# Column sums of a full attention made for two heads together every eight slots, with a ring of sixteen exponential tiles

## The chip, the cores and the metric

The kernel runs on one core of one Trainium2 chip. The metric is device time in microseconds (us) for one launch, lower is better. Engines are named as the profile names them: PE (TensorE matmuls), PEld (its weight loads), DVE (VectorE), ACT (ScalarE), POOL (GpSimd), SP (the engine that issues DMAs).

## What is computed

The input `x` has 8 sequences of 512 tokens with 128 features. Four layers follow one another, each added to `x`: a causal attention with 16 heads, a gated feed-forward layer, a second attention, and the feed-forward layer again. The second attention is the one that matters here:

```python
scores = softmax(q @ k.T * scale)                 # full: 16 heads, 512 x 512, float32
entropy = -sum(scores * log(clip(scores, 1e-8)))  # per query
max_attn = scores.max(-1)
influence = scores.sum(axis=-2)                   # per key: a sum over the queries
importance = -entropy.mean(heads) * 0.4 + max_attn.mean(heads) * 0.3 + influence.mean(heads) * 0.3
idx = top_k(importance, 51)                       # the heavy tokens
```

The 51 heavy tokens and 64 compressed ones are then the keys of a small attention. `influence` is the column sum of the full attention's probabilities.

## The kernel before

Work is written out by hand as **slots**. Each engine runs one loop over slots `g`, and its instructions for a slot stand in program order. Semaphores tie the engines together. Sequence `b` starts 64 slots after sequence `b-1` and takes some 290 slots, so the stages of up to five sequences overlap. A sequence's own slot number is `a`. Work that falls into the same slot has the same `a` modulo 64; that remainder is called the **phase** below.

The full attention of the second layer runs through `a` = 96 to 159, one tile of 128 queries by 512 keys in each slot: head 0 tile 0, head 0 tile 1, and so on (4 tiles to a head, 16 heads, 64 tiles to a sequence, 512 in all). For tile `n`:

- PE makes the scores one slot ahead (`full_scores`, L1223, one matmul of 48 rows by 512 columns) into one of three PSUM banks; it waits until the bank's last reader, tile `n-3`'s entropy on DVE (L955), is done.
- DVE takes the row maxima (L1045), ACT makes the exponentials into the SBUF tile `E[n % NE]` with their row sums (L811) and the logarithm of the sum (L814), POOL makes a threshold (L680), and a slot later DVE makes the entropy sum from scores and exponentials (L955), which frees the bank. After a head's last tile DVE inverts the row sums (L1058).
- PE makes the head's column sums (`influence`, L1231) one slot after that: for each of the 4 query tiles a matmul with one column of weights (the inverted row sums) and the 512 exponentials streamed, in float32. Each fills one row of the bank `INFL`, at partitions 0, 32, 64 and 96, so the four stand beside one another in the array. A float32 matmul is two instructions, so a call is 8. All heads add up in the same bank; ACT copies it out at `a` = 162 (L878).
- `NE` is 8: two heads of exponentials. ACT waits for the column sums of a head before its tiles are written again (`s_bi`).

In PE's slot the order is: the scores of the next tile; the sequence's own work of this slot (projections, feed-forward matmuls, transposes, small attention); `influence`; then the causal scores of the first attention (L1159 to L1164 in phases 0 to 23, L1181 to L1185 in phases 32 to 55), the small attention's first scores (L1265, phases 56 to 63) and the weighted sums (L1199). The causal scores are read by DVE (L916) and ACT (L798) in the next slot, the small scores by DVE (L923).

`influence` is called in every fourth slot: head `h` at `a` = 101 + 4`h`, which is the phases 37, 41, 45, ... round to 33, all of them 1 modulo 4.

Of the kernel before, what the change touches and what calls it, by code (L numbers as in the profile page):

```python
# [9 lines left out]
BF16 = mybir.dt.bfloat16  # L10
# [3 lines left out]
P = 128  # L14
# [8 lines left out]
def hybrid_block(nc, x, w_qkv, b_qkv, w_out, b_out, wq_b, wk_b, wv_b, wo_b, w_gate, w_up, w_down, out):  # L23
    B, T, D = x.shape
    H, HD = 16, D // 16
    NT = T // P
# [12 lines left out]
    AL = 4  # L39
# [13 lines left out]
    with ExitStack() as ctx:  # L53
        def sb(name, shape, dt=F32):
            return ctx.enter_context(nc.sbuf_tensor(name, shape, dt))
# [14 lines left out]
        group = sb("group", [P, NT, L])  # L70
        neghalf = sb("neghalf", [P, NT])
        eps = sb("eps", [P, NT])
        setup = sb("setup", [P, 8 * T])
        wload = setup[:, 0:4 * P].rearrange("p (i d) -> p i d", i=4)
        wfp = setup[:, 4 * P:4 * P + 9 * P].rearrange("p (i d) -> p i d", i=3)
        wint = setup[:, 13 * P:22 * P].bitcast(I32).rearrange("p (i d) -> p i d", i=3)
# [64 lines left out]
        wt = sb("wt", [P, 2, NT, H])  # L141
        kw = sb("kw", [P, 2, NT, P])
        ncl = sb("ncl", [P, 2, NT, H])
        nln = sb("nln", [P, 2, NT, H])
        wrep = sb("wrep", [P, NT, P])
        den = sb("den", [P, L])
        rden = sb("rden", [P, L])
        vden = sb("vden", [L, H])
        vrden = sb("vrden", [L, H])
        NE = 8  # L150
        E = setup[:, :].rearrange("p (n t) -> p n t", n=NE)
        alibi = setup[0:1, 22 * P:].bitcast(BF16).rearrange("p (a t) -> p a t", a=AL + 1)
        junk = sb("junk", [P, T])
        nmB = [sb(f"nmB{s}", [P, H, NT]) for s in range(2)]
        Z = [sb(f"Z{s}", [P, H, NT]) for s in range(2)]
# [8 lines left out]
        infl = sb("infl", [P, T])  # L164
        imp = sb("imp", [P, NT])
        diag = sb("diag", [P, NT, P])
        hits = sb("hits", [P, NT, T + P])
        alibi_i = hits[0:1, :, :].rearrange("p a t -> p (a t)")[:, 0:AL * T].bitcast(I32).rearrange(
            "p (a t) -> p a t", a=AL)
        cnt = sb("cnt", [P, 3, NT])  # L170
# [245 lines left out]
        NMAIN = NT * H  # L416
# [139 lines left out]
        with nc.Block() as block:  # L556
# [345 lines left out]
            def _(dve):  # L902
# [80 lines left out]
                def count_ranks(b):  # L983
                    dve.wait_ge(s_full[7], turn[7]["row", b] + 1)
                    row = bank[7]
                    for t in range(NT):

                        dve.tensor_scalar(hits[:, t, t * P:T], row[:, t * P:T], imp[:, t:t + 1], None, ALU.is_gt,
                                          ALU.add, accum_out=cnt[:, 0, t:t + 1])
                        if t:  # L990
                            dve.tensor_scalar(hits[:, t, 0:t * P], row[:, 0:t * P], imp[:, t:t + 1], None, ALU.is_ge,
                                              ALU.add, accum_out=cnt[:, 2, t:t + 1])
                        else:
                            dve.memset(cnt[:, 2, 0:1], 0.0)
                        last = dve.scalar_tensor_tensor(out=hits[:, t, T:T + P], in0=row[:, t * P:(t + 1) * P],
                                                        scalar=imp[:, t:t + 1], in1=tri[:, :], op0=ALU.is_equal,
                                                        op1=ALU.mult, accum_out=cnt[:, 1, t:t + 1])
                    last.then_inc(s_free[7], 1)
                    dve.wait_ge(s_free[7], turn[7]["row", b] + 1)
                    dve.tensor_tensor(rank2[:, :], cnt[:, 0, :], cnt[:, 1, :], ALU.add).then_inc(s_cnt, 1)  # L1000
                    dve.wait_ge(s_cnt, 2 * b + 1)
                    dve.tensor_tensor(rank[:, :], rank2[:, :], cnt[:, 2, :], ALU.add).then_inc(s_cnt, 1)
                    dve.wait_ge(s_cnt, 2 * b + 2)
                    for t in range(NT):
                        last = dve.tensor_scalar(sel[:, t, :], iota_f[:, :], rank[:, t:t + 1], None, ALU.is_equal)
                    last.then_inc(s_sel, 1)
# [32 lines left out]
                for g in range(SLOTS + 1):  # L1039
                    now = own_slots(g)  # L1040
                    m = main_tile(g)
                    if m:
                        mb, h, t, n = m
# [11 lines left out]
                    if before and before[2] == NT - 1:  # L1055
                        mb, h, t, n = before
                        dve.wait_ge(s_be, n + 1)
                        dve.reciprocal(rz[mb % 2][:, h, :], Z[mb % 2][:, h, :]).then_inc(s_brz, 1)  # L1058
                    for b, a in now:
# [26 lines left out]
                        if a == P_V + 1:  # L1086
                            dve.wait_ge(s_vw, b + 1)
                            for t in range(NT):
                                last = dve.tensor_tensor(
                                    vA[:, t, :, 0:HD],  # L1090
                                    bank[5][:, t * P:(t + 1) * P].rearrange("p (h d) -> p h d", d=HD),
                                    bv[:, :].rearrange("p (h d) -> p h d", d=HD), ALU.add)
# [40 lines left out]
            def _(pe):  # L1133
# [92 lines left out]
                def influence(mb, h):  # L1226
                    if h == 0 and mb:
                        pe.wait_ge(s_icp, mb)
                    pe.wait_ge(s_brz, H * mb + h + 1)
                    for t in range(NT):  # L1230
                        last = pe.matmul(INFL[QROWS * t:QROWS * t + 1, :], rz[mb % 2][:, h, t:t + 1],  # L1231
                                         E[:, (NT * h + t) % NE, :], start=(h == 0), stop=(h == H - 1))
                    last.then_inc(s_bi, 1)
# [55 lines left out]
                for g in range(SLOTS):  # L1289
# [5 lines left out]
                    for b, a in now:  # L1295
# [40 lines left out]
                        for c in range(2):  # L1336
# [3 lines left out]
                            if a == C_NT[c]:  # L1340
                                claim(7, "norm", c, b)
                                pe.wait_ge(s_nrm, b + 1)
                                for t in range(NT):
                                    last = pe.transpose(bank[7][0:H, t * P:(t + 1) * P], nrm[:, c, t, :], identf[:, :])
                                last.then_inc(s_full[7], 1)
                        if a == C_WT:
                            claim(7, "wt", b)
                            pe.wait_ge(s_wn, 2 * (b + 1))
                            for c in range(2):
                                for t in range(NT):  # L1350
                                    at = (c * NT + t) * H
                                    last = pe.matmul(bank[7][:, at:at + H], ew[:, c, t * P:(t + 1) * P],
                                                     identf[0:H, 0:H], start=True, stop=True)
# [47 lines left out]
                            project_out(1, b, wqb[:, 3, :])  # L1401

                    n = g - FIRST - M_AT - INFL_LAG
                    if n >= 0 and n % NT == 0 and n // NMAIN < B:
                        influence(n // NMAIN, n % NMAIN // NT)

                    for b, a in now:
                        for u in range(3 * H):
# [38 lines left out]
```

## Time and profile before

| | |
|---|---|
| median of 3 runs | 1942.5 us (1940.46 to 1942.92) |
| profiled execution, its time | 1941.34 us |
| its span, first to last instruction | 1939.2 us |
| full attention's tiles run | from 244.9 us to about 1794 us |
| granted TensorE clock, mean | 0.687 of 2.4 GHz |
| PE / DVE / ACT / POOL busy | 79% / 63% / 52% / 20% |

The profile is one execution. A matmul's end is modelled, so "busy" for PE is a loose number; where work stands on PE is better read from starts. A granted clock of 0.5 in a stretch is 1.2 GHz and 1.0 is 2.4 GHz.

### The profile page before, as it was taken

The numbers are of one execution on the slowest core, as the hardware profiler recorded it, in microseconds if no ns is written. First come the engines' busy times: TensorE is split into PE (matmuls) and PEld (weight loads), VectorE is DVE, ScalarE is ACT, GpSimd is POOL, SyncE is SP. The second block draws the span as 40 slices with busy tenths as digits, with TensorE's granted clock in tenths as the row PEclk, the third lists the DMA queues.
The fourth block names the chain that finished last, engine by engine and source line by source line (L and its number), as shares of the span: only waits on it lengthen the run. The fifth ranks groups of instructions, "written<-read, shape, count | busy, mean of one in ns | idle before, by whom it ended". The sixth has DMA issues, their size and how long they took to land.

```text
span 1939.2 us, 26667 instructions
## 1 busy us (share of the span) xinstructions
PE 1524.0 (79%) x8717; PEld 690.2 (36%) x8717; DVE 1224.2 (63%) x3259; ACT 1006.8 (52%) x2542; POOL 385.6 (20%) x900
## 2 busy tenths in 40 slices
PE   1687787878788888898889888788888878678655
PEld 1333443343344343353334343344334332321312
DVE  1503568866976577756876587757786667787211
ACT  1052276466556655656556655665565757546122
POOL 3110311320133011410133022310221012110100
PEclk9555588667766677668667786777666867665555
DMA  2110111121012110112012110221011002100000
GB/s 59 31 36 17 44 52 17 37 60 23 19 41 60 23 22 14 47 44 44 3 49 52 23 24 12 73 36 27 13 35 34 12 8 49 28 13 12 15 10 6
DMA packets 65626, 59.28 MB, mean 31 GB/s; under 512 B 11936, under 2 KB 63184, under 8 KB 65488
## 3 DMA queue, kind: packets, MB, share of 16 engines
q1 hardware_dynamic: 65488, 57.58, 13.3%
q8 instruction: 69, 1.13, 0.3%
q14 instruction: 69, 0.57, 0.1%
HBM read 39.10 MB, written 18.27 MB: 30 GB/s over the span
## 4 chain that ended last, share of the span: by engine, by line
PE 50%; DVE 23%; ACT 13%; issue 6%; POOL 5%; DMA 1%; ACTq 0%; SPq 0%; POOLq 0%; DVEq 0%
PE bank L1231 7%; PE bank L1271 7%; DVE nm L916 6%; DVE junk L955 5%; ACT setup L811 4%; PE bank L1223 4%; PE bank L1199 3%; PE bank L1254 3%; PE bank L1181 3%; PE bank L1159 3%; ACT pT L798 3%; DVE nmB L1045 3%; POOL xn L652 3%; DVE nm L923 2%; PE bank L1390 2%
## 5 line engine op out<-in xcount | busy, mean ns | idle before, releaser
L811 ACT ACTIVATE setup<-bank,nmB 128x512 f32<-128x512 f32 x512 | 350.3, 684 | 291.7 <-DVE nmB L1045 291.6
L955 DVE SCALAR_TENSOR_TENSOR junk<-bank,thr,setup 128x512 f32<-128x512 f32 x512 | 379.4, 741 | 84.8 <-POOL thr L680 81.5
L1045 DVE TENSOR_REDUCE nmB<-bank 128x1 f32<-128x512 f32 x512 | 351.2, 686 | 97.5 <-PE bank L1223 97.0
L1223 PE MATMUL bank<-k_stacks,q_stacks 48*128 48x512 bf16 x512 | 248.6, 487 | 135.5 <-DVE junk L955 133.1
L680 POOL TENSOR_TENSOR thr<-lnZ,nmB 128x1 f32<-128x1 f32 x512 | 96.5, 189 | 1223.5 <-ACT lnZ L814 1223.2
L916 DVE TENSOR_REDUCE nm<-bank 128x1 f32<-128x512 f32 (+3 forms) x512 | 223.7, 483 | 141.4 <-PE bank L1164 138.8
L798 ACT ACTIVATE pT<-bank 128x512 f32<-128x512 f32 (+1 forms) x384 | 184.1, 520 | 174.4 <-PE bank L1185 172.1
L1159 PE MATMUL bank<-k_stacks,q_stacks 52*128 52x512 bf16 (+3 forms) x512 | 177.1, 393 | 38.7 <-DMA k_stacks<-part_dram 17.7
L1231 PE MATMUL bank<-setup,rz 128*1 128x512 f32 x1024 | 196.6, 852 | 0.0
L1181 PE MATMUL bank<-q_stacks,k_stacks 55*128 55x384 bf16 (+3 forms) x512 | 159.2, 359 | 38.3 <-ACT pT L798 32.8
L1223 PEld LDWEIGHTS bank<-k_stacks,q_stacks 48*128 48x128 bf16 x512 | 49.5, 97 | 321.7 <-DVE junk L955 247.4
L1159 PEld LDWEIGHTS bank<-k_stacks,q_stacks 52*128 52x128 bf16 x512 | 54.5, 107 | 189.0 <-issue 121.8
L893 ACT ACTIVATE p<-bank 115x512 f32<-115x512 f32 x128 | 75.3, 588 | 87.3 <-PE bank L1390 87.0
L1199 PE MATMUL bank<-pT,vA 128*9 128x512 f32 (+3 forms) x1024 | 115.0, 554 | 1.0 <-ACT pT L798 1.0
L1162 PE MATMUL bank<-maskr,maskw 64*128 64x64 bf16 x512 | 114.6, 232 | 0.0
L1390 PE MATMUL bank<-s_stacks,kcst 51*115 51x512 bf16 x128 | 75.5, 590 | 49.4 <-ACT p L893 19.5
L814 ACT ACTIVATE lnZ<-Z 128x1 f32<-128x1 f32 x512 | 103.9, 203 | 16.2
L1164 PE MATMUL bank<-maskr,maskw 64*128 64x64 bf16 x512 | 109.0, 219 | 0.0
L1271 PE MATMUL bank<-xnT,wuT 128*128 128x512 f32 x96 | 81.8, 947 | 31.6 <-DVE gated L949 30.3
L1181 PEld LDWEIGHTS bank<-q_stacks,k_stacks 55*128 55x128 bf16 x512 | 52.7, 103 | 145.4 <-issue 81.5
L1183 PE MATMUL bank<-maskr,maskw 64*128 64x64 bf16 x512 | 104.2, 218 | 0.0
L811 ACT ACTIVATION_READ_ACCUMULATOR setup<-bank,nmB 128x1 f32 x512 | 102.2, 200 | 0.0
(193 smaller groups left out, 2437.4 us busy)
## 6 DMA issues: line engine op xcount, KB each, us to landing
part_dram<-part SPq DMA_DIRECT2D x16, 768.0 KB, 3.2
q_stacks<-part_dram SPq DMA_DIRECT2D x192, 64.0 KB
k_stacks<-part_dram SPq DMA_DIRECT2D x192, 64.0 KB
s_stacks<-part_dram SPq DMA_DIRECT2D x48, 128.0 KB
x<-in_L_attn_a_x_dram SPq DMA_DIRECT2D x8, 256.0 KB, 3.2
x_dram<-x SPq DMA_DIRECT2D x8, 256.0 KB, 2.2
x<-x_dram SPq DMA_DIRECT2D x8, 256.0 KB, 2.9
out_dram<-x SPq DMA_DIRECT2D x8, 256.0 KB, 2.2
```

The lines of the kernel that those rows point to most:

```text
L798: act.activation(pT[h % HPQ][:, c * T:c * T + WIDTH[c]], bank[3 + u % 2][:, 0:WIDTH[c]], ACT.Exp).then_inc(s_free[3 + u % 2], 1)
L811: act.activation(E[:, n % NE, :], RING[n % RN][:, :], ACT.Exp, bias=nmB[mb % 2][:, h, t:t + 1], accum_out=Z[mb % 2][:, h, t:t + 1]).then_i ...
L916: last = dve.tensor_reduce(nm[0][:, t, h:h + 1], bank[k][:, at:at + (t + 1) * P], AX_X, ALU.max, negate=True)
L955: dve.scalar_tensor_tensor(out=junk[:, :], in0=RING[n % RN][:, :], scalar=thr[mb % 2][:, h, t:t + 1], in1=E[:, n % NE, :], op0=ALU.max, op ...
L1045: dve.tensor_reduce(nmB[mb % 2][:, h, t:t + 1], RING[n % RN][:, :], AX_X, ALU.max, negate=True).then_inc(s_bm, 1)
L1159: pe.matmul(bank[k][:, at:at + (t + 1) * P], qst[0][0:A_SC, h, t * P:(t + 1) * P], kst[0][0:A_SC, h, 0:(t + 1) * P], start=True, stop=True)
L1162: pe.matmul(bank[k][:, at + t * P:at + t * P + HF], maskw[:, 2, :], maskr[:, 2, :], start=False, stop=True, skip_group_check=True)
L1181: pe.matmul(bank[k][:, at:at + w], kst[0][0:A_MX, h, j * P:(j + 1) * P], qst[0][0:A_MX, h, j * P:T], start=True, stop=True)
L1199: last = pe.matmul(bank[5][QROWS * j:QROWS * j + HD + 1, k * P:T], vA[:, k, HPQ * g + j, :], pT[j][:, c * T + at:c * T + at + T - k * P], ...
L1223: pe.matmul(RING[n % RN][:, :], qst[1][0:B_SC, h, t * P:(t + 1) * P], kst[1][0:B_SC, h, :], start=True, stop=True).then_inc(s_bs, 1)
L1231: last = pe.matmul(INFL[QROWS * t:QROWS * t + 1, :], rz[mb % 2][:, h, t:t + 1], E[:, (NT * h + t) % NE, :], start=(h == 0), stop=(h == H - 1))
L1271: pe.matmul(bank[7][:, :], w, xnT[u][:, :], start=True, stop=True).then_inc(s_full[7], 1)
```

## The change

`influence` is called for two heads in a row, in every eighth slot. The pair's slot is that in which its second head was made before; its first head comes four slots later than before. The exponentials of 16 tiles are kept instead of 8. To have the room, the Ln of the norms is written over its input, the rank counting's scratch is 512 wide instead of 640 and borrows `infl` for one of its outputs.

```diff
-        setup = sb("setup", [P, 8 * T])
+        setup = sb("setup", [P, 16 * T])
...
-        nln = sb("nln", [P, 2, NT, H])
+        nln = ncl
...
-        NE = 8
+        NE = 16
         E = setup[:, :].rearrange("p (n t) -> p n t", n=NE)
-        alibi = setup[0:1, 22 * P:].bitcast(BF16).rearrange("p (a t) -> p a t", a=AL + 1)
+        alibi = setup[0:1, 22 * P:32 * P].bitcast(BF16).rearrange("p (a t) -> p a t", a=AL + 1)
...
-        hits = sb("hits", [P, NT, T + P])
+        hits = sb("hits", [P, NT, T])
...
-                        last = dve.scalar_tensor_tensor(out=hits[:, t, T:T + P], in0=row[:, t * P:(t + 1) * P],
+                        last = dve.scalar_tensor_tensor(out=infl[:, t * P:(t + 1) * P], in0=row[:, t * P:(t + 1) * P],
...
                     n = g - FIRST - M_AT - INFL_LAG
-                    if n >= 0 and n % NT == 0 and n // NMAIN < B:
-                        influence(n // NMAIN, n % NMAIN // NT)
+                    if n >= 0 and n % (2 * NT) == NT and n // NMAIN < B:
+
+                        for h in range(n % NMAIN // NT - 1, n % NMAIN // NT + 1):
+                            influence(n // NMAIN, h)
```

So the calls in phases 5, 13, 21, 29, 37, 45, 53 and 61 go away, and those in phases 1, 9, 17, 25, 33, 41, 49 and 57 are doubled.

## Rows read from the trace of the kernel before

**Rows 1.** The page, busy time of each engine over the span.

```profile
PE 1524.0 (79%) x8717; PEld 690.2 (36%) x8717; DVE 1224.2 (63%) x3259; ACT 1006.8 (52%) x2542; POOL 385.6 (20%) x900
```

**Rows 2.** The page, the chain that ended last, by engine and by line.

```profile
PE 50%; DVE 23%; ACT 13%; issue 6%; POOL 5%; DMA 1%; ACTq 0%; SPq 0%; POOLq 0%; DVEq 0%
PE bank L1231 7%; PE bank L1271 7%; DVE nm L916 6%; DVE junk L955 5%; ACT setup L811 4%; PE bank L1223 4%; PE bank L1199 3%; PE bank L1254 3%; PE bank L1181 3%; PE bank L1159 3%; ACT pT L798 3%; DVE nmB L1045 3%; POOL xn L652 3%; DVE nm L923 2%; PE bank L1390 2%
```

**Rows 3.** Groups of instructions: busy us, mean ns | idle before them, releaser.

```profile
L955 DVE SCALAR_TENSOR_TENSOR junk<-bank,thr,setup 128x512 f32<-128x512 f32 x512 | 379.4, 741 | 84.8 <-POOL thr L680 81.5
L1223 PE MATMUL bank<-k_stacks,q_stacks 48*128 48x512 bf16 x512 | 248.6, 487 | 135.5 <-DVE junk L955 133.1
L1231 PE MATMUL bank<-setup,rz 128*1 128x512 f32 x1024 | 196.6, 852 | 0.0
```

**Rows 4.** Windows: stretch, its us, busy us of PE, PEld, DVE, ACT, POOL, clock.

```profile
822.00:1038.00 216.00, 183.75 (x1088) 83.95 (x1088) 151.47 (x406) 124.27 (x313) 46.42 (x107) 0.70 0.15 33
1797.00:1939.00 142.00, 79.20 (x264) 35.74 (x256) 27.81 (x86) 28.42 (x42) 11.95 (x16) 0.54 0.04 9
```

**Rows 5.** Timeline of PE around one call at 2.4 GHz: start, us.

```profile
914.34 0.39 PE L1223 MATMUL bank<-k_stacks,q_stacks 48*128 48x512 bf16 x1
914.65 1.04 PE L1231 MATMUL bank<-setup,rz 128*1 128x512 f32 x8
915.62 0.59 PE L1265 MATMUL bank<-kcst,s_stacks 48*128 48x115 bf16 x8
```

**Rows 6.** Timeline of PE around one call at 1.2 GHz, phases 55 to 58 of the last sequence.

```profile
1720.89 0.61 PE L1223 MATMUL bank<-k_stacks,q_stacks 48*128 48x512 bf16 x1
...
1723.31 0.60 PE L1223 MATMUL bank<-k_stacks,q_stacks 48*128 48x512 bf16 x1 [0.16 <-DVE junk L955]
1723.84 1.89 PE L1231 MATMUL bank<-setup,rz 128*1 128x512 f32 x8
1725.66 0.95 PE L1265 MATMUL bank<-kcst,s_stacks 48*128 48x115 bf16 x8
1726.41 0.63 PE L1223 MATMUL bank<-k_stacks,q_stacks 48*128 48x512 bf16 x1
```

**Rows 7.** Timeline of PE, two matmuls of different lines in a row without L1231.

```profile
904.61 0.39 PE L1223 MATMUL bank<-k_stacks,q_stacks 48*128 48x512 bf16 x1
904.63 0.38 PE L1181 MATMUL bank<-q_stacks,k_stacks 55*128 55x512 bf16 x1
```

**Rows 8.** Chain in order of time, 829 to 1038 us: first, middle, last L1231 piece.

```profile
830.56 1.67 PE bank L1231 x8
...
897.51 0.97 PE bank L1231 x8
...
1008.72 1.82 PE bank L1231 x8
```

**Rows 9.** Timeline, readers that had waited for PE after a call: [idle before].

```profile
849.79 0.69 DVE L1045 TENSOR_REDUCE nmB<-bank 128x1 f32<-128x512 f32 x1 [1.87 <-PE bank L1223]
...
882.74 0.60 ACT L798 ACTIVATE pT<-bank 128x512 f32<-128x512 f32 x1 [0.57 <-PE bank L1185]
...
930.64 0.64 DVE L923 TENSOR_REDUCE nm<-bank 128x4 f32<-128x460 f32 x1 [1.89 <-PE bank L1265]
...
983.67 0.42 DVE L916 TENSOR_REDUCE nm<-bank 128x1 f32<-128x256 f32 x1 [0.86 <-PE bank L1164]
...
1011.21 0.69 DVE L916 TENSOR_REDUCE nm<-bank 128x1 f32<-128x512 f32 x1 [1.06 <-PE bank L1164]
```

**Rows 10.** Windows: a call's own stretch and one right behind it, clock seventh.

```profile
941.90:943.80 1.90, 1.90 (x10) 0.14 (x10) 0.51 (x1) 1.62 (x5) 0.16 (x2) 0.50 0.00 0
944.70:947.70 3.00, 3.00 (x17) 1.19 (x16) 2.92 (x9) 2.09 (x5) 0.22 (x1) 1.00 0.00 0
```

**Rows 11.** The waits, 244 to 1797 us: who for whom, total us, times, longest.

```profile
PEld bank L1223 <- DVE junk L955: 247.4, 212, 6.2
ACT setup L811 <- DVE nmB L1045: 291.6, 193, 6.8
```

## The prediction

> **What bounds the kernel now.** I read the page first. PE is the busiest engine, 79% of the span, DVE has 63% [rows 1]. Half of the chain that ended last lies on PE and a quarter on DVE [rows 2]: two engines that hand the path to one another, neither saturated. The column sums, L1231, hold 7% of the chain, some 136 us, out of 196.6 us that they are busy [rows 2, 3]. So about 7 tenths of them lie on the path and 3 tenths are hidden. Then the windows: in the steady stretch of one sequence, 216 us for 64 slots (3.4 us a slot), PE is busy for 184 and DVE for 151 us, at a mean granted clock of 0.70 [rows 4]. The change touches only the stretch in which full attention tiles run, up to 1797 us; the 142 us behind it [rows 4] and the first 245 us have no such call.
>
> The waits tell what the path looks like in between: the weight load for the next scores waits 247 us for DVE's entropy, 212 times, and ACT's exponential 292 us for DVE's maximum [rows 11]. In a slot without much matmul work the loop PE, DVE, ACT, POOL, DVE sets the pace and PE waits; in a slot with much of it PE sets the pace and DVE waits. A matmul that is moved from one slot to another four slots away is therefore not neutral: where it leaves, DVE's own work may have been just behind it, and where it comes, PE is already late.
>
> **What one call costs.** At the upper clock the matmul before a call starts at 914.34, the call at 914.65, the next matmul behind it at 915.62 [rows 5]: 0.31 us in, 0.97 us through. At the lower clock it is 1723.31, 1723.84, 1725.66: 0.53 in, 1.82 through [rows 6]. Halving the clock doubles whatever is streaming and leaves the rest. So 1.82 - 0.97 = 0.85 us of a call is streaming at 2.4 GHz (1.70 at 1.2 GHz), and 0.97 - 0.85 = 0.12 us is fixed, in which nothing streams behind it. Likewise 0.22 of the 0.31 us is the scores' own streaming and 0.09 us is fixed. That the fixed parts belong to the switch between kinds of matmul is seen where scores are followed by causal scores: 904.61 and 904.63, 0.02 us apart [rows 7].
>
> **What the change takes off PE.** 64 of 128 calls are joined to another, and each loses at most 0.12 + 0.09 = 0.21 us: 64 x 0.21 = 13 us of PE's time, less where the call stood behind a projection or transpose, since the switch to the 48- and 52-row matmuls then stays. By the Trainium skill, "TensorEngine Tiling (Array Packing)", section Key Properties, a change of the tiling mode drains the array; the trace agrees with 0.12 and 0.09 us. Taken alone that rule would give 1941 - 13 = 1928 us.
>
> **What it moves.** The rest of a call, 0.85 or 1.70 us, is not removed but moved from phases 5 modulo 8 to phases 1 modulo 8. I price both sides along the chain.
>
> *The stretch of 829 to 1038 us* (one round of 16 phases with calls) has eleven pieces of L1231 on the chain, the first, a middle and the last in [rows 8]. Six are calls that will be doubled: 1.67 (phase 33), 1.81 (41), 0.97 (49), 1.81 (1), 1.82 (9), 1.77 (17). A second body lengthens this path by each piece less its fixed 0.12: 9.85 - 0.72 = 9.1 us. Five are calls that go: phases 37, 45, 61, 13 and 21, together 8.1 us. But a path shortens only until the next one takes over, and that is told by how long the engine that reads PE next had been idle for PE [rows 9]. Phase 37: 1.87 idle, above the call's 1.70, so all of it, 1.8 with the entry. Phase 45: ACT idle 0.57. Phase 61: 1.89, all. Phase 13: 0.86, and 0.1 before the next reduction. Phase 21: 1.06. Sum 1.8 + 0.6 + 1.9 + 1.0 + 1.1 = 6.4 us. The calls in phases 5, 29 and 53 are off the chain and give nothing. Net for one sequence: 9.1 - 6.4 = +2.7 us.
>
> *Counted in the same way over all calls*: 48 of the 64 doubled ones are on the chain, with 75.5 us of pieces; less 48 x 0.12 that is +69.7 us. Of the 64 that go, 38 are on the chain with 64.4 us, and the readers' idle time behind them lets 45.4 us through. Net +24 us.
>
> *A place where it can be seen by eye.* In the last sequence the slots of phases 56 and on take 1723.31 - 1720.89 = 2.42 us without a call and 1726.41 - 1723.31 = 3.10 us with one [rows 6]. A call of 1.82 us costs 0.68 there, since PE had idle time to give. Two calls four slots apart cost 2 x 0.68; a pair costs 0.68 + 1.70. Joining them costs 1.0 us net where one might expect a gain of 0.2.
>
> **What is not shown by these rows.** The 16 doubled calls off the chain (phase 57 in seven sequences, most of phase 25) have some cover: a second body costs between nothing and 16 x 0.85 to 1.70 = 14 to 27 us. The waits behind them are of the order of a body, so I take 3 us.
>
> The clock: the granted clock is 0.50 during a call and 1.00 right behind it, after a stretch in which PE had no idle time [rows 10]. A second body that begins then streams in 0.85 us instead of 1.70. If all did: 69.7 - 48 x 0.85 = 29 us off. On the other side half of the places where a call had filled PE's time are gone (37 and 61, for example, that are cold themselves), and where the clock then stays low, PE's other work there takes twice as long. Bounds -29 and about +15; I take -9.
>
> ACT's waits: the scores of tile `n+2` are issued behind the pair in PE's order, and ACT needs the head's sums only 16 tiles after writing it, so `s_bi` is never last, with 8 tiles nor with 16: 0. The first head of a sequence now finds `INFL` copied out seven slots before instead of three: 0. ACT's copy of `INFL` in phase 34 waits for a pair instead of a call, up to 1.7 us in 8 places; behind it in ACT's queue stand exponentials of causal scores that PE makes after the pair anyway, so it adds nothing to the pair's own price. The Ln in place, the other scratch for the ranks (same shapes, and its bank was read by PE before) and the larger `setup` change no instruction's size: 0. No DMA and nothing on SP or POOL moves.
>
> **Sum.** +69.7 - 45.4 + 3 - 9 = +18 us on the profiled execution's 1941.3 us: 1959 us. The median of the runs shown is 1.2 us above that execution: 1960 us. The bounds of the unknown terms alone give 1941 + 24 - 29 = 1936 to 1941 + 24 + 27 + 15 = 2007, of which the far end would need every cover gone.
>
> **Rivals.**
>
> *PE-bound throughout: faster.* If PE were late by more than a whole call wherever a call goes, the readers' idle time would let all 64.4 us through and the switches too: 69.7 - 64.4 - 6 = 0 on this chain, and as all calls would be on it, -13: 1928 to 1935 us. It decides from the point where DVE's idle time behind the removed calls exceeds 1.8 us. For it: PE's 184 of 216 us [rows 4], phases 37 and 61. Against: 0.57, 0.86 and 1.06 us in three other phases [rows 9] and three phases off the chain.
>
> *The clock gives it back.* Pairs at 1.2 GHz hold PE without a gap for 3.4 us, and the clock rises inside the pair and stays for the causal work behind it. With -29 us for the bodies, the time is 1941 + 24 - 29 + 3 = 1939 us, with a third of it 1955. By the Trainium skill, "TensorE: Matmul & The Clock Gate", section "Part 1: The HAM clock gate", activity is what releases the throttle; the rise in [rows 10] agrees, but the same rule takes the clock away where calls are removed.
>
> *The cover of neighbours is gone too.* The late pair pushes into the next slot, whose own feed-forward or projection work was also on the path, phases 25 and 57 come onto it in full (+14 to +27), and the emptied slots lose their high clock: 1975 to 1985 us.
>
> *Nothing.* Three score banks absorb a body and DVE catches up in the two slots behind: 1938 to 1946 us. Against it: DVE has a maximum and an entropy (0.69 and 0.74 us in [rows 9, 3]) as its stock, less than a body at 1.2 GHz.
>
> **Chances.** Forecast, +8 to +30: 0.52. Worse: 0.13. PE-bound, faster: 0.14. Clock gives back: 0.14, half of it ending faster. Nothing: 0.07. One measurement of this kernel can tell 0.2% (3.9 us) from no change. So faster 0.21, same 0.10, slower 0.69. The range for eight in ten is 1932 to 1978 us; the forecast's own is 1949 to 1972.
>
> **What would show it.** Right: L1231 still streams as before, PE's busy time and the wait for "issue" ahead of L1231 fall (the latter to half), and yet the span grows; the slots of phases 1 modulo 8 get longer by about a body and those of phases 5 modulo 8 shorter by less; PE's waits for DVE's entropy grow in the emptied slots, and DVE's waits for PE's scores behind the pairs. L1231's share of the chain rises from 7%. Wrong, if the emptied slots shorten by the whole call, or if the mean granted clock rises well above 0.687 with pairs that pass in 0.97 + 0.85 us where the call passed in 1.82.

## The result, and the profile after

The changed kernel takes 1964.8 us (median of 4 runs, 1961.9 to 1968.7), the kernel before 1942.0 us (4 runs, 1940.5 to 1942.9): ratio 1.0116, 95% interval 1.0089 to 1.0143. It is 22.8 us slower. The forecast was 1960 us, slower. The sum that led there was right in total and wrong in two of its terms, as the experiments show. Each time below is the median of its runs; one run of `drop_only`, the slowest of its ten at 1947.5 us, counts as a slow one and is left out of its ratio.

The page of the changed kernel, its span, the busy times, the granted clock in 40 slices and the chain:

```profile
span 1959.8 us, 26659 instructions
PE 1541.5 (79%) x8717; PEld 712.6 (36%) x8717; DVE 1221.1 (62%) x3259; ACT 1006.9 (51%) x2542; POOL 385.7 (20%) x900
PEclk9555578668676766667765867666766866666555
PE 50%; DVE 24%; ACT 13%; issue 6%; POOL 4%; DMA 1%; ACTq 0%; SPq 0%; POOLq 0%; DVEq 0%
```

The same number of matmuls keep PE busy for 17.5 us longer than in [rows 1]. Less work is done in its switches, so what grew is the time of the matmuls. The mean granted clock fell from 0.687 to 0.668. Two groups of the kernel before that [rows 3] does not have:

```profile
L1045 DVE TENSOR_REDUCE nmB<-bank 128x1 f32<-128x512 f32 x512 | 351.2, 686 | 97.5 <-PE bank L1223 97.0
L1181 PE MATMUL bank<-q_stacks,k_stacks 55*128 55x384 bf16 (+3 forms) x512 | 159.2, 359 | 38.3 <-ACT pT L798 32.8
```

The groups of the changed kernel that answer to these and to [rows 3]:

```profile
L955 DVE SCALAR_TENSOR_TENSOR junk<-bank,thr,setup 128x512 f32<-128x512 f32 x512 | 379.4, 741 | 83.4 <-POOL thr L680 80.1
L1045 DVE TENSOR_REDUCE nmB<-bank 128x1 f32<-128x512 f32 x512 | 351.3, 686 | 117.8 <-PE bank L1223 117.6
L1181 PE MATMUL bank<-q_stacks,k_stacks 55*128 55x384 bf16 (+3 forms) x512 | 164.3, 368 | 39.1 <-ACT pT L798 33.5
L1231 PE MATMUL bank<-setup,rz 128*1 128x512 f32 x1024 | 178.5, 832 | 0.0
```

The column sums themselves (L1231) are busy for 18.1 us less than before. A pair shows 1.90 or 3.59 us below, where two single calls show 2.08 or 3.78 [rows 5, 6]; 64 pairs save some 12 us by that. The rest is not accounted for here. DVE's and ACT's instructions have the size they had. But the causal scores of L1181 now take 368 ns in the mean instead of 359, and DVE waits 118 us for PE's scores instead of 97.

Two pairs in the timeline of PE, one at the upper clock and one at the lower (start, us):

```profile
1107.50 1.90 PE L1231 MATMUL bank<-setup,rz 128*1 128x512 f32 x16
1109.33 0.28 PE L1181 MATMUL bank<-q_stacks,k_stacks 55*128 55x256 bf16 x1
...
1125.72 3.59 PE L1231 MATMUL bank<-setup,rz 128*1 128x512 f32 x16
1129.25 0.73 PE L1265 MATMUL bank<-kcst,s_stacks 48*128 48x115 bf16 x8
```

1.83 us and 3.53 us from the pair's start to the next matmul. Those are the single call's 0.97 and 1.82 [rows 5, 6] and a body of 0.85 or 1.70 on top: a joined call does lose its switches, and a pair costs what was worked out. Of all 64 pairs, 15 pass in 1.83 us and 20 in 3.50 us or more; the others lie between. From the start of each call or pair to the next matmul of another line the column sums hold PE for 189.0 us in the kernel before and for 175.1 us in the changed one, 13.9 us less, against 13 us forecast.

Now a place where a call was taken away. These are windows over phases 29, 30 and 31 of one round of 64 slots (stretch, its us, busy us of PE, PEld, DVE, ACT, POOL, then the granted clock, DMA share, GB/s). First the kernel before:

```profile
1032.81:1037.32 4.51, 4.32 (x14) 0.86 (x13) 2.20 (x6) 4.45 (x12) 1.32 (x3) 0.62 0.10 24
1037.32:1038.61 1.29, 1.29 (x13) 0.21 (x9) 0.69 (x1) 1.26 (x3) 0.17 (x1) 1.00 0.00 1
1038.61:1042.34 3.73, 2.86 (x25) 2.37 (x21) 1.95 (x6) 2.57 (x8) 2.32 (x4) 1.00 0.52 99
```

Then the changed kernel:

```profile
1027.92:1030.89 2.97, 2.97 (x6) 0.77 (x5) 1.44 (x4) 2.91 (x9) 0.00 (x0) 0.50 0.11 28
1030.89:1033.27 2.38, 2.38 (x10) 0.22 (x10) 1.36 (x3) 2.35 (x6) 1.30 (x2) 0.50 0.19 53
1033.27:1039.23 5.96, 5.17 (x25) 4.30 (x21) 1.95 (x6) 2.70 (x8) 2.59 (x4) 0.50 0.50 112
```

The slot of the call got shorter by 1.54 us; the call had taken 1.33 us, from 1035.99 to 1037.32. The two slots behind it hold the same matmuls (the counts of a window include those that reach over its edge) and got longer by 1.09 and 2.23 us, and they run at 1.2 instead of 2.4 GHz. Three slots with 8 matmuls fewer take 11.31 us instead of 9.53. It is so in nearly every sequence: over the seven times that phases 30 and 31 follow each other, from one start of L1223 to the next, they take 36.4 us together in the kernel before and 55.3 in the changed one. What happens in the last of them is in PE's timeline. In the kernel before (start, us):

```profile
1040.46 1.95 PE L1352 MATMUL bank<-identf,s_stacks 16*128 16x16 f32 x16
```

In the changed kernel:

```profile
1035.71 3.59 PE L1352 MATMUL bank<-identf,s_stacks 16*128 16x16 f32 x16
```

Sixteen small matmuls that nobody changed, on the path, at half the clock.

### The profile page after: what moved, and what is told of

The parts are those of the page before. It is cut to its first block, busy times and chain, and to the rows that moved or that the text cites. A ratio compares the mean times of both kernels' runs of the same rounds, so it can differ in the third digit from the quotient of the medians.

```text
span 1959.8 us, 26659 instructions
## 1 busy us (share of the span) xinstructions
PE 1541.5 (79%) x8717; PEld 712.6 (36%) x8717; DVE 1221.1 (62%) x3259; ACT 1006.9 (51%) x2542; POOL 385.7 (20%) x900
## 3 DMA queue, kind: packets, MB, share of 16 engines
q1 hardware_dynamic: 65488, 57.58, 13.2%
## 4 chain that ended last, share of the span: by engine, by line
PE 50%; DVE 24%; ACT 13%; issue 6%; POOL 4%; DMA 1%; ACTq 0%; SPq 0%; POOLq 0%; DVEq 0%
PE bank L1231 8%; PE bank L1271 7%; DVE nm L916 7%; DVE junk L955 5%; PE bank L1199 4%; ACT setup L811 4%; DVE nmB L1045 3%; PE bank L1223 3%; PE bank L1181 3%; ACT pT L798 3%; PE bank L1254 3%; POOL xn L652 2%; PE bank L1159 2%; PE bank L1149 2%; DVE nm L923 2%
## 5 line engine op out<-in xcount | busy, mean ns | idle before, releaser
L1223 PE MATMUL bank<-k_stacks,q_stacks 48*128 48x512 bf16 x512 | 251.1, 491 | 135.8 <-DVE junk L955 133.6
L1181 PE MATMUL bank<-q_stacks,k_stacks 55*128 55x384 bf16 (+3 forms) x512 | 164.3, 368 | 39.1 <-ACT pT L798 33.5
L1231 PE MATMUL bank<-setup,rz 128*1 128x512 f32 x1024 | 178.5, 832 | 0.0
L1223 PEld LDWEIGHTS bank<-k_stacks,q_stacks 48*128 48x128 bf16 x512 | 49.8, 97 | 315.7 <-DVE junk L955 223.6
L1199 PE MATMUL bank<-pT,vA 128*9 128x512 f32 (+3 forms) x1024 | 121.8, 582 | 1.0 <-ACT pT L798 1.0
L1162 PE MATMUL bank<-maskr,maskw 64*128 64x64 bf16 x512 | 114.0, 230 | 0.0
L1390 PE MATMUL bank<-s_stacks,kcst 51*115 51x512 bf16 x128 | 72.1, 563 | 48.9 <-DVE o L935 19.3
L1164 PE MATMUL bank<-maskr,maskw 64*128 64x64 bf16 x512 | 108.6, 218 | 0.0
L1183 PE MATMUL bank<-maskr,maskw 64*128 64x64 bf16 x512 | 106.0, 222 | 0.0
L1185 PE MATMUL bank<-maskr,maskw 64*128 64x64 bf16 x512 | 102.0, 211 | 0.0
```

What stands on the lines that cost most here:

```text
L1162: pe.matmul(bank[k][:, at + t * P:at + t * P + HF], maskw[:, 2, :], maskr[:, 2, :], start=False, stop=True, skip_group_check=True)
L1181: pe.matmul(bank[k][:, at:at + w], kst[0][0:A_MX, h, j * P:(j + 1) * P], qst[0][0:A_MX, h, j * P:T], start=True, stop=True)
L1199: last = pe.matmul(bank[5][QROWS * j:QROWS * j + HD + 1, k * P:T], vA[:, k, HPQ * g + j, :], pT[j][:, c * T + at:c * T + at + T - k * P], ...
L1223: pe.matmul(RING[n % RN][:, :], qst[1][0:B_SC, h, t * P:(t + 1) * P], kst[1][0:B_SC, h, :], start=True, stop=True).then_inc(s_bs, 1)
```

## The experiments

Each was timed beside the kernel before on the same chip; its ratio is to that. A **body** is what a call streams, 0.85 or 1.70 us. I call **path theory** the prediction's accounting: a body costs its time where the chain runs through PE, and a removed call gives what its readers had idled. Its rival is the **clock theory**: the moved calls are also what had brought the clock to 2.4 GHz for the matmuls behind them.

### The ring alone, and the ring with single calls one head late

`ring_only` is the changed kernel with the old rule for the calls. 

> All of the change but the pairs: sixteen exponential tiles, the Ln in place and the smaller rank scratch, with one head's column sums every four slots as before. My theory (the pairs' placing in PE's order makes the loss) expects the time of the kernel before, 1942 us within 3 us. If a part of the 22.8 us loss came from the new layout or the in-place steps, this kernel would be at 1945 to 1965 us.

Measured: 1943.3 us (11 runs) against 1939.4, ratio 1.0020 (1.0008 to 1.0033).

`late_single` makes each head's sums alone, four slots later (the last two heads of a sequence together).

```diff
-                    if n >= 0 and n % (2 * NT) == NT and n // NMAIN < B:
-                        for h in range(n % NMAIN // NT - 1, n % NMAIN // NT + 1):
+                    if n >= 0 and n // NMAIN < B:
+                        heads = {NT * (k + 1): (k,) for k in range(H - 2)}
+                        heads[NMAIN - NT] = (H - 2, H - 1)
+                        for h in heads.get(n % NMAIN, ()):
```

> The ring of sixteen with single calls, each head four slots later than before (the last two heads together, so that the bank is full in time). No other pairs. If lateness or the reach over sixteen tiles costs anything, this kernel shows it; if only the placing of PE's work counts, it differs from the ring alone (1943 us) by one pair in each sequence and one empty phase: 1940 to 1952 us.

Measured: 1941.3 us (10 runs) against 1940.3, ratio 0.9994 (0.9974 to 1.0014). By these ratios the ring and the in-place steps cost 4 us (2 to 6), and with the lateness of the sums on top -1 us (-5 to +3). I take 0 to 4 us for them; whether the 0.2% of the first is real stays open. The loss is in the pairs.

### Only the added body, only the removed call

`add_only` is the kernel before with the second body of a pair, against a column of zeros, but nothing taken away (`nocol` is set to zeros at the start, not shown):

```diff
...
                     pe.wait_ge(s_brz, H * mb + h + 1)
+                    if h % 2:
+                        for t in range(NT):
+                            pe.matmul(INFL[QROWS * t:QROWS * t + 1, :], nocol[:, t:t + 1],
+                                      E[:, (NT * h + t) % NE, :], start=False, stop=False)
```

> The kernel before, with four more matmuls in each call of phases 1 modulo 8: the same exponentials streamed against a column of zeros, so that they add nothing to the sums. It is the second body of a pair without the call that is taken away elsewhere. By the sum along the chain it costs +69.7 us less what the clock gives back (up to 29) and with up to 27 for calls off the chain: 1985 to 2015 us, 2005 likeliest. The rival that pairs run at the upper clock and are cheap expects 1975 us or less; the rival that three score banks absorb a body expects under 1955 us.

Measured: 1969.9 us (4 runs, 1947 to 1977) against 1939.4, ratio 1.0131 (1.0080 to 1.0182): +25 us (+16 to +35) by the ratio.

`drop_only` takes the calls away and adds nothing; it leaves the even heads out of the influence:

```diff
-                    if n >= 0 and n % NT == 0 and n // NMAIN < B:
+                    if n >= 0 and n % (2 * NT) == NT and n // NMAIN < B:
                         influence(n // NMAIN, n % NMAIN // NT)
```

(The waits on the sums' semaphore count every second head.) 

> The kernel before without the column sums of the even heads (their influence is left out of the importances): the calls of phases 5 modulo 8 go and nothing takes their place. By the chain 64.4 us of them lie on the path, and the readers' idle time lets 45.4 us through: 1897 us, 1890 to 1910. If PE were the bound in those slots the time would fall by the whole 64.4 us and the switches, to 1870 to 1878 us. If the emptied slots lose their high clock the gain is smaller than 45 us: 1905 to 1925 us.

Measured: 1927.2 us (10 runs) against 1939.4, ratio 0.9940 (0.9911 to 0.9970): -12 us (-17 to -6).

Both halves come out far below the path theory's size, +64 and -45 us. The clock's rows say why. Span and mean granted clock of `add_only` are

```profile
core 0: 1945.5 us, clock 0.724
```

and of `drop_only`

```profile
core 0: 1928.9 us, clock 0.645
```

against 0.687 before. With more matmuls the mean clock is higher, with fewer it is lower. Inside each kernel, too, the time goes with the clock: the four runs of `add_only` took 1947, 1966, 1974 and 1977 us at 0.724, 0.714, 0.712 and 0.708, and the nine of `drop_only` go from 1919 us at 0.659 to 1944 us at 0.634. (The trace of `add_only` is that of its quickest run.)

Where the time goes can be counted in the traces. The score matmul of L1223 opens each of the 512 slots. From one of its starts to the next, summed over all slots, these kernels differ from the kernel before by (us, one traced execution each):

| | phases 1 mod 8 | phases 5 mod 8 | the other 48 phases | PE busy in those 48 |
|---|---|---|---|---|
| `ring_only` | -2.5 | -2.3 | +1.9 | +0.7 |
| changed kernel | +73.1 | -73.4 | +21.7 | +23.9 |
| `add_only` | +60.7 | -8.9 | -46.0 | -45.5 |
| `drop_only` | +12.2 | -75.2 | +52.1 | +55.4 |

In the 48 phases no matmul was added or taken away. There `add_only` wins back 46 us of the 52 us that it pays in the others, and `drop_only` gives away 52 us of the 63 us that it gains. PE is busy for as much less or more, with the same matmuls: that is their clock, and not a wait for another engine. The mean granted clock over those 48 phases is 0.752 in the kernel before, 0.715 in the changed one, 0.801 in `add_only` and 0.685 in `drop_only`. In the changed kernel the phases with pairs and the emptied ones cancel, and the whole loss stands in slots whose matmuls nobody touched.

By the ratios the two halves add up to +13 us, with up to 4 us for the ring to +17, of 22.8 measured. If the parts simply add, their intervals cover the rest.

### Pairs in the other slots

The same kernel with the pairs in phases 5 modulo 8 (heads 1 and 2, 3 and 4, ...).

```diff
-                    if n >= 0 and n % (2 * NT) == NT and n // NMAIN < B:
-
-                        for h in range(n % NMAIN // NT - 1, n % NMAIN // NT + 1):
+                    if n >= 0 and n // NMAIN < B:
+                        heads = {0: (0,), NMAIN - NT: (H - 1,)}
+                        for k in range(2, H, 2):
+                            heads[NT * k] = (k - 1, k)
+                        for h in heads.get(n % NMAIN, ()):
                             influence(n // NMAIN, h)
```

> Pairs again, but in the phases 5 modulo 8: heads 1 and 2, 3 and 4, up to 13 and 14 together, heads 0 and 15 alone; the same ring of sixteen. Only which slots are doubled differs from the changed kernel. The same accounting on the trace of before gives: bodies added in phases 45, 53, 61, 5, 13, 21, 29, of which 30 calls with 51.7 us of pieces are on the chain, +48.1 us; calls gone from phases 41, 49, 57, 1, 9, 17, 25, of which the readers' idle time lets about 59.6 us through; bodies off the chain +5. Net -6 us: 1936 us, 1925 to 1948. If a pair is bad by itself, wherever it stands (it takes the clock's pattern apart, or a gap of 3.5 us for DVE is never made up), it is as slow as the changed kernel, 1960 us or more.

Measured: 1984.1 us (4 runs) against 1939.4, ratio 1.0225 (1.0211 to 1.0239), +44 us. The path theory is refuted as a way to tell one placing from another: it expected the better of the two kernels here and got the worse one. Windows over phase 1, then over phases 2 to 5, in the kernel before:

```profile
939.22:944.04 4.82, 4.66 (x23) 1.50 (x22) 3.16 (x7) 3.67 (x9) 2.27 (x7) 0.50 0.00 0
944.04:953.27 9.23, 8.47 (x57) 3.36 (x56) 8.89 (x23) 5.72 (x14) 2.55 (x5) 0.97 0.05 11
```

and with the pairs in the other slots:

```profile
952.75:955.75 3.00, 2.84 (x14) 1.40 (x14) 2.98 (x7) 2.35 (x6) 1.87 (x5) 0.50 0.00 0
955.75:968.63 12.88, 12.88 (x62) 4.45 (x62) 10.04 (x24) 8.28 (x19) 2.94 (x6) 0.56 0.03 8
```

Without its call phase 1 is 1.82 us shorter. The four slots behind it fall from a clock of 0.97 to 0.56 and take 3.65 us more, of which the pair in phase 5 explains at most a body of 1.70. Over all eight sequences phases 2 to 5 take 98.1 us instead of 68.6, and eight bodies are at most 14 of that. Counted as above, this kernel's phases 1 and 5 modulo 8 differ from the kernel before by +5.3 us together, and the other 48 by +41.9 us. The path theory's -6 us is not far from the first number; it has nothing for the second.

### Work that has no use, put into the emptied slots

`after_filled` is the changed kernel with the zero body in seven emptied slots of a sequence, `after_three` in those of phases 13, 29 and 61 alone. The edit of the second:

```diff
+                    if n >= 0 and n // NMAIN < B and n % NMAIN in (24, 40, 56):
+                        pe.wait_ge(s_brz, n // NT + 1)
+                        for t in range(NT):
+                            pe.matmul(INFL[QROWS * t:QROWS * t + 1, :], nocol[:, t:t + 1],
+                                      E[:, (n % NMAIN + t) % NE, :], start=False, stop=False)
```

> The changed kernel, and in seven of the eight emptied slots of a sequence four float32 matmuls of the size of a call against a column of zeros, which add nothing to the sums: 56 bodies of 0.97 to 1.82 us more on PE. My accounting along the chain says that they cost what the removal let through, 45 us x 56/64 = 40 us, and more now that the pairs are late: 2000 to 2015 us. The theory that the emptied slots cost the clock says that the clock comes back behind them (slots 30, 31, 38 and 14 as short as before) and pays for most: 1965 to 1980 us, mean clock above 0.70.

> The changed kernel with the added zero matmuls in three of the emptied slots alone, phases 13, 29 and 61, behind which the clock was high in the kernel before and is low in the changed one. Clock theory: the slots 14, 30, 31 and 62 get back their high clock, and the kernel is no slower than the changed one, 1948 to 1966 us, with the mean clock between 0.668 and 0.710. Path theory: 24 more bodies of 1.8 us on PE, 20 to 40 us slower, 1985 to 2005 us.

Measured: 1959.9 us (4 runs) against 1940.3, ratio 1.0092 (1.0061 to 1.0124), and 1954.9 us (6 runs) against 1938.1, ratio 1.0080 (1.0060 to 1.0100). The changed kernel has 1.0116. `after_filled` adds 56 bodies, 48 us of streaming at 2.4 GHz or 95 us at 1.2, and the kernel is no slower than the changed one, within the intervals. The clock theory had its mean clock right (0.710) and its time 5 us too high. Its windows over phases 29, 30 and 31:

```profile
1030.55:1035.33 4.78, 4.78 (x14) 0.87 (x13) 2.20 (x6) 4.68 (x12) 1.30 (x2) 0.50 0.07 17
1035.33:1037.05 1.72, 1.72 (x13) 0.22 (x10) 0.77 (x2) 1.24 (x4) 0.37 (x2) 0.70 0.06 20
1037.05:1040.77 3.72, 3.31 (x25) 2.81 (x21) 1.90 (x6) 1.99 (x5) 2.22 (x3) 0.86 0.47 123
```

10.22 us with a useless call in phase 29, 11.31 without it. Over the seven sequences phases 30 and 31 take 41.8 us here, against 55.3 in the changed kernel and 36.4 before; in the last two of the seven the clock stays at 0.50 in spite of the call. This is the test that settles the cause of what the emptied slots failed to give. The path theory's 2000 us and 1985 us are out by 40 and 30 us.

### One single call taken away

`drop_29` and `drop_21` are the kernel before without the sums of one head, 14 or 12, which is left out of the influence. The first (the second has 12 in place of 14, and ACT's waits count one call less):

```diff
-                    if n >= 0 and n % NT == 0 and n // NMAIN < B:
+                    if n >= 0 and n % NT == 0 and n // NMAIN < B and n % NMAIN // NT != 14:
```

> The kernel before without one single call of each sequence, the column sums of head 14 in phase 29 (left out of the importances): 8 calls of 1.82 us less PE work, nothing in their place. By the chain 5 of them are on it and their readers' idle time lets 6.6 us through: 1934 us against 1940. The clock theory takes the slots of the changed kernel as its guide, where phase 29 is 1.5 us shorter and phases 30 and 31 are 0.6 and 2.2 us longer with no high clock left in them: the kernel is 5 to 10 us slower although it does less, 1945 to 1952 us.

> The same with head 12 in phase 21, behind which the clock is low in the kernel before as well. Here the clock theory has nothing to take away: phase 21 gets 1.5 us shorter, phase 22 longer by 0.6 us, as in the changed kernel, in some seven sequences: 6 us faster, 1931 to 1937 us. The chain gives 1.0 us in each of 7 sequences, 1933 us. Both theories agree here; it is the contrast to phase 29.

Measured: `drop_29` 1954.2 us (6 runs) against 1938.1, ratio 1.0089 (1.0065 to 1.0113); `drop_21` 1949.4 us (6 runs), ratio 1.0052 (1.0034 to 1.0070). Both do 8 calls less and both are slower, by 17 and 10 us. The eight calls of phase 29 take from 0.97 to 1.82 us in the kernel before, 13.2 us together, and not 8 times 1.82 as I had written. The first goes as the clock theory said, and further. Its windows over phases 29, 30 and 31:

```profile
1032.18:1035.33 3.15, 3.15 (x6) 0.77 (x5) 1.44 (x4) 3.08 (x8) 0.19 (x1) 0.50 0.10 18
1035.33:1037.82 2.49, 2.44 (x11) 0.23 (x10) 1.36 (x3) 2.46 (x6) 1.30 (x2) 0.50 0.20 53
1037.82:1043.78 5.96, 5.17 (x25) 4.29 (x22) 1.95 (x6) 2.70 (x8) 2.60 (x4) 0.50 0.56 99
```

They are those of the changed kernel, though all other calls stand where they stood: 11.60 us against 9.53. Over the whole trace phase 29 takes 10.9 us less, phases 30 and 31 take 19.3 us more, and phase 34 another 13.1 us.

The second is a miss for both theories. Its windows over phases 21 to 24 and 25 to 28, before:

```profile
1007.35:1021.92 14.57, 10.22 (x54) 2.99 (x50) 13.38 (x38) 7.13 (x19) 4.50 (x9) 0.50 0.36 100
1021.92:1032.81 10.89, 9.01 (x38) 3.55 (x38) 7.76 (x19) 8.19 (x22) 5.25 (x9) 0.79 0.01 2
```

and without the call in phase 21:

```profile
999.41:1012.80 13.39, 8.92 (x47) 2.94 (x43) 13.25 (x38) 7.03 (x19) 4.53 (x9) 0.50 0.40 108
1012.80:1024.88 12.08, 10.42 (x37) 3.81 (x37) 7.75 (x19) 9.32 (x24) 5.45 (x10) 0.64 0.03 5
```

The clock right behind is low in both. What is gained there, 1.18 us, is lost four to seven slots later, 1.19 us, at a clock of 0.64 instead of 0.79. Four of the eight sequences show this fall to 0.64 (from 0.79 to 0.81). So the effect of a call on the clock is not confined to the slots behind it, and I can't tell from these rows what carries it so far. That I had looked only at the next slots was the mistake in the expectation. The profiled execution of this kernel (1942.8 us) was also the quickest of its six, so the trace doesn't hold all of the 10 us.

### Calls moved to where PE waited, and waits filled with zeros

With sixteen tiles a head's sums may be made in any of ten slots. `idle_slots` and `idle_slots2` use that for single calls at chosen places; the list shown is that of `idle_slots2`.

```diff
-        INFL_LAG = 5
+        INFL_AT = (7, 15, 22, 25, 27, 30, 33, 37, 43, 46, 49, 53, 57, 61, 63, 65)
...
+                    n = g - FIRST - M_AT
+                    for mb in range(B):
+                        for h in range(H):
+                            if n - NMAIN * mb == INFL_AT[h]:
+                                influence(mb, h)
```

> The ring of sixteen used in another way: one head to a call, each put into that slot of its reach in which PE waited longest in the trace of before (phases 39, 47, 54, 58, 59, 62, 0, 7, 11, 14, 20, 22, 24, 28, 31, 33). By the chain alone nearly all of the 140 us of column sums would leave the path: 1830 to 1870 us. If the calls were what raised the clock for the matmuls behind them, part is lost where they leave and part comes where they go: 1890 to 1935 us. As slow as the changed kernel, if the clock's pattern counts for everything.

> The kernel with calls in chosen slots again (1924 us), with the calls of heads 6, 7 and 10 to 13 put back to the phases 1, 5, 17, 21, 25 and 29 of the kernel before and head 3 to phase 57. In the first choice the slots 0 to 7 took 25.4 us together against 22.6 before, since the high clock behind the call in phase 1 was lost. If the clock behind a call counts, this comes back in six sequences, 17 us: 1905 to 1918 us. If only idle time counts, the kernel gets slower than 1924 us, since seven calls go back into slots where PE had none.

Measured: 1924.0 us (4 runs) against 1940.3, ratio 0.9925 (0.9899 to 0.9952); then 1908.1 us (6 runs) against 1938.1, ratio 0.9835 (0.9813 to 0.9857). The second beats both kernels, by 30 us the one before. It keeps a call in phases 1, 5, 17, 25 and 29, behind which a high clock had stood in the kernel before, and in 21, 33 and 57, and has the other eight in PE's waits. Its range from the clock, 1905 to 1918 us, held. In its windows the phases 2 to 5 are as before and phases 21 to 24 are shorter:

```profile
923.77:932.79 9.02, 8.34 (x57) 3.29 (x56) 8.80 (x23) 5.69 (x14) 2.84 (x6) 1.00 0.04 11
987.34:1001.37 14.03, 9.07 (x48) 2.66 (x48) 13.38 (x38) 6.98 (x19) 4.52 (x9) 0.65 0.34 103
```

The path theory had put the first choice at 1830 to 1870 us: it promised over 50 us too much, as it had promised too much in `drop_only`. Which of the eight calls that were put back gave how much was not tested.

`idle_fill` puts bfloat16 matmuls of zeros into waits of the kernel before.

```diff
...
+        FILL = {7: 8, 30: 4, 43: 4, 54: 3, 55: 2, 56: 3}
...
+                        for _ in range(FILL.get(n % NMAIN, 0)):
+                            pe.matmul(INFL[:, :], none_w[:, :], none_x[:, :], start=False, stop=False,
+                                      skip_group_check=True)
```

> The kernel before, and at the end of six slots of each sequence in which PE then waits for DVE (phases 39, 62, 11, 22, 23, 24: 4.1, 2.2, 2.2, 1.3, 1.3 and 1.4 us of wait) 2 to 8 bfloat16 matmuls of zeros, 0.21 or 0.43 us each, that add zero to the influence bank. They have no use for the result. If the time follows PE's work on the path, nothing or a little more: 1940 to 1960 us. If the clock is what the moved calls took away, filling waits with matmuls gives some back for free: the slots 40, 41, 63 to 1 and 25 run at the upper clock, 1900 to 1930 us.

Measured: 1954.7 us (4 runs) against 1940.3, ratio 1.0075 (1.0046 to 1.0104), mean clock 0.682 to 0.689. The clock theory's hope failed. More matmuls by themselves don't raise the mean clock here. In the trace phases 42 to 44 take 64.6 us over the sequences instead of 55.2, with a clock of 0.50 in four of them where the kernel before has it in one, and phase 17 takes 5.1 us more. That the filling of phase 39 came too early, so that the clock had fallen again before PE's next long piece, is my reading and was not tested. Not every wait of PE is free to be filled.

## Why the prediction was right, and where it wasn't

**What bounds the kernel.** Right: PE and DVE hand the path to one another (50% and 24% of the chain), and moving work between slots is not neutral. L1231's share of the chain rose from 7% to 8%.

**The call's price and the switches.** Right in size: pairs pass in 1.83 and 3.53 us, and the column sums hold PE for 13.9 us less. The wait for "issue" ahead of L1231's weight loads did not halve, as I had said it would; it grew from 53 to 100 us (121 to 189 times). Why is not shown; it was not part of the sum.

**The added bodies.** Forecast +69.7 + 3 = +73 us before the clock; with the -9 us for the clock put on this side, +64 us. Measured alone, +25 us (+16 to +35). The term that was mis-sized is the clock's share on this side: not 9 us but some 48 (38 to 57), beyond the 29 that I had bounded it by. That bound priced the second bodies alone at the upper clock, and left out that the matmuls behind them gain too: 46 us in the trace of `add_only`. In the changed kernel the phases with pairs grew by 73.1 us. The 3 us for calls off the chain hid a change of the chain: it now holds all eight pairs of phase 25 and four of phase 57, where it had held three calls and one.

**The removed calls.** Forecast -45.4 us. Measured alone, -12 us (-17 to -6). Here the clock had only "+15 on the other side" in the bounds. The runs put what is missing at about +33: `drop_29`, with less work and 17 us more time, and the three slots of phases 29 to 31, show the mechanism. The step behind the -45.4 was wrong as well. It let a slot shorten only by what its reader had idled, and only where the call lay on the chain; in the stretch of 829 to 1038 us it gave phase 29 nothing, and that slot shortened by 1.54 us. Over the whole trace the emptied slots shortened by 73.4 us, of calls of 92.8 us. They gave more than forecast, and the other slots, at the lower clock, took it back.

**The sum.** +18 us forecast, +22.8 measured. The two errors, -39 and +33 us against my terms, cancel nearly, and that was luck. A pair moves work, and the clock lost at its old place was about what was gained at its new one; nothing in the prediction weighed the two. `pairs_other` shows that this can't be relied on: the same accounting gave -6 us there and the chip +44. The reason given for the loss, bodies that cost more than the emptied slots give, is not what the trace shows. The changed slots sum to -0.3 us, and the 21.7 us stand in the 48 other phases, where PE is busy for 23.9 us longer with the same matmuls. No run holds the clock still, so what the clock did inside the changed slots stays unseparated.

**The rivals.** PE-bound throughout is out: `drop_only` gave -12 us, not -64 and the switches. (The emptied slots did shorten by most of their calls; the time came back elsewhere.) "Nothing" is out by the result. "The clock gives it back" was right for the added half and blind for the other. "The cover of neighbours is gone too" named the emptied slots' lost clock, which is what the traces show, though at 1975 to 1985 us it was priced too high. By the Trainium skill, "TensorE: Matmul & The Clock Gate", section "Part 1: The HAM clock gate", activity releases the throttle; phases 2 to 5 without their call in phase 1, and phases 30 and 31 without the one in phase 29, agree. I had written that it cuts both ways, and then took -9 us between bounds that were each too narrow.

**What should show.** DVE's waits for PE's scores grew, 97 to 118 us: right. PE's waits for DVE's entropy should have grown in the emptied slots; they fell in all from 380 to 357 us (224 for the weight load, 134 for the matmul). PE's slower work may have filled the time; that is not shown. Of the two signs of being wrong, the second did not come: pairs pass in 1.83 us in places, but the mean clock fell. The first came in part: the slots of phases 37 and 53 shortened by more than their calls (14.6 us for 12.7, and 9.4 for 8.6), those of phase 29 by most of them (11.3 for 13.2), all eight phases by four fifths.

## What to carry to other kernels

Where the granted clock moves between its two levels, as here, a matmul's price is not its time: ask what the clock does in the slots behind it, with it and without it, and price an added and a removed piece by that on both sides. A batch of matmuls in a slot of its own can be what keeps the next ones fast, so gathering them into fewer, longer bursts can lose more than their switches save; here a kernel with 13 us of switches saved was 23 us slower. If a ring of buffers gives freedom in time, spend it on choosing the slot of each single piece (-30 us) rather than on pairing them (+23 us), and try it on the chip. The path accounting foretold no placing here; the ranges that took the clock behind each slot from the trace of a neighbouring kernel held for `after_three` and `idle_slots2`, but not for `drop_29` and `drop_21`.

## What was not expected of the hardware

- Taking work away made the kernel slower: 8 calls less, 13.2 us of matmuls, +17 us (ratio 1.0089, 1.0065 to 1.0113).
- Adding 56 bodies without use to the changed kernel did not make it slower (ratio to before 1.0092, 1.0061 to 1.0124, against 1.0116, 1.0089 to 1.0143), with the mean clock at 0.710 instead of 0.668.
- The effect reaches far: a call gone from phase 21 lowered the clock in phases 25 to 28 from 0.79 to 0.64.
- Some of these kernels vary more from run to run, and the time goes with the mean clock: `drop_only` 1919 to 1944 us (0.659 to 0.634) and `add_only` 1947 to 1977 (0.724 to 0.708), where the kernel before keeps within 1934 to 1946 on that chip.
